# A macaron block on one core: the output weights' first half loaded earlier, to a place of its own, and the second half's products moved ahead of the first latents

### What is the reference?

```python
x = x + 0.5 * ffn(layernorm(x))      # shared expert + top 2 of 8 experts
x = x + attn(layernorm(x))
x = x + 0.5 * ffn(layernorm(x))

def attn(h):                         # 16 heads, DN 128, DR 64, DV 128
    cq = rms_norm(h @ w_qa.T, q_a_ln_w)
    q = (cq @ w_qb.T).reshape(b, s, H, DQ).transpose(0, 2, 1, 3)   # q_pe part rotated
    ckv = h @ w_kva.T                                              # k_pe part rotated
    kv = (rms_norm(ckv[..., :KVLR], kv_a_ln_w) @ w_kvb.T)          # k_nope, v per head
    attn = softmax(causal(q_full @ k_full.T * scale))
    out = (attn @ v).transpose(0, 2, 1, 3).reshape(b, s, H * DV)
    return out @ w_o.T
```

### What does the change do?

The first half of wo (heads 0 to 7) becomes a fifteenth raw part, loaded after the xs load of dispatched tile 22. Its place, wo_first, lies over the place of wvo_l, which is written later; the products read wo_first for the first half. The second half is loaded after the outputs of tile 1, into wo_raw as before, and the load after tile 3 is gone. The second half's products, and ScalarE's and VectorE's copies of them, move out of the first attention round: on TensorE to the point between the down projections and the transposes of the latents of sequence 0, on ScalarE behind the mean squares, on VectorE behind the latents.

```diff
--- before.py
+++ after.py
@@ -41,7 +41,7 @@
 BATCHES = [(0, 5), (5, 11), (11, 16)]
 DOWNS_FIRST = [NT, 10]
 NXS, NY, NYG = 4, 3, 8
-NRAW = 14
+NRAW = 15
 SMALL, NSMALL = {}, 0
 for _n, _w in (("tri8", NE * NE), ("upto8", NE * NE), ("pick", TOPK * NE), ("first_row", NE), ("index", NE),
                ("tiles_at", NT), ("steps", NS), ("token", NT)):
@@ -142,6 +142,11 @@
         wea_raw = sb("wea_raw", [P, NE, HID], c=fold)
         web_raw = sb("web_raw", [P, NE, HID], c=fold)
         fold.close()
+
+        wo_place = ExitStack()
+        sb("before_wo", [P, 4 * NH * P], c=wo_place)
+        wo_first = sb("wo_first", [P, NH // 2, HID], c=wo_place)
+        wo_place.close()
         wq1_h = sb("wq1_h", [P, NH * P], F32R)
         wq1_l = sb("wq1_l", [P, NH * P], F32R)
         wq2 = sb("wq2", [P, NH * P], F32R)
@@ -287,7 +292,7 @@
         v_pads = sem("v_pads")
         sp_again = sem("sp_again")
         sp_a1 = sem("sp_a1")
-        sp_a2 = [sem(f"sp_a2{i}") for i in range(2)]
+        sp_a2 = sem("sp_a2")
         sp_xs = [sem(f"sp_xs{i}") for i in range(NXS)]
         sp_yg = [sem(f"sp_yg{i}") for i in range(NYG)]
         sp_yr = [sem(f"sp_yr{i}") for i in range(2 * TPS)]
@@ -498,6 +503,7 @@
                 raw_parts.append((rot2_raw[64 * i:64 * i + 64, :, :], d["wqbp"][P:QLR]))
             raw_parts.append((kvbv_raw[:, :, 0:64], kv[:, :, 0, :]))
             raw_parts.append((kvbv_raw[:, :, 128:192], kv[:, :, 1, :]))
+            raw_parts.append((wo_first[:, :, :], d["wo"][:, 0:NH // 2, :]))
             assert len(raw_parts) == NRAW
 
             def ffn(f):
@@ -542,10 +548,8 @@
                     sp.wait_ge(v_c, t - 2)
                 place, s_ = first_outputs(t)
                 sp.dma_start(place, yt_v[:, t, :]).then_inc(s_, 16)
-                if t in (1, 3):
-                    half = t // 2
-                    hs = slice(8 * half, 8 * half + 8)
-                    sp.dma_start(wo_raw[:, hs, :], d["wo"][:, hs, :]).then_inc(sp_a2[half], 16)
+                if t == 1:
+                    sp.dma_start(wo_raw[:, NH // 2:NH, :], d["wo"][:, NH // 2:NH, :]).then_inc(sp_a2, 16)
 
             ffn(1)
 
@@ -750,7 +754,7 @@
                 for p in range(2 * q, 2 * q + 2):
                     for e in range(2):
                         last = mm(B[WVO_BANK[q]][:, (p % 2) * HID:(p % 2 + 1) * HID], kvbv_raw[:, p, 64 * e:64 * e + P],
-                                  wo_raw[:, 2 * p + e, :], start=(e == 0), stop=(e == 1))
+                                  (wo_first if p < NH // 4 else wo_raw)[:, 2 * p + e, :], start=(e == 0), stop=(e == 1))
                 last.then_inc(t_w, 1)
 
             def attention():
@@ -855,14 +859,16 @@
                 pe.wait_ge(v_pad, 1)
                 query_weights(0)
                 query_weights(1)
-                pe.wait_ge(sp_a2[0], 16)
                 pe.wait_ge(a_ry, NS)
                 output_weights(0)
                 output_weights(1)
                 transpose_x(0)
                 down_projections(0)
+                pe.wait_ge(sp_a2, 16)
+                pe.wait_ge(v_aw, 7)
+                output_weights(2)
+                output_weights(3)
                 transpose_latents(0)
-                pe.wait_ge(v_aw, 6)
                 for j in range(2):
                     pe.wait_ge(v_at, j + 1)
                     queries(0, 0, j)
@@ -883,12 +889,7 @@
                                 down_projections(b + 1, c)
                             if u == 2 and gi == 3 and not last:
                                 transpose_latents(b + 1)
-                        if first and gi == 0:
-                            pe.wait_ge(sp_a2[1], 16)
-                            output_weights(2)
-                            pe.wait_ge(v_aw, 7)
-                            output_weights(3)
-                        else:
+                        if not (first and gi == 0):
                             head_outputs(c - 1, (gi - 1) % NHG, par if gi else 1 - par)
                         for j in range(2):
                             if end:
@@ -1141,6 +1142,8 @@
                 high_x(0)
                 copy_latents(0)
                 mean_squares(0)
+                high_output_weights(2)
+                high_output_weights(3)
                 high_latents(0, 0)
                 copy_queries(0)
                 high_queries(0, 0)
@@ -1160,10 +1163,7 @@
                         exponentials(c, 0)
                         if gi == 2 and not last:
                             mean_squares(b + 1)
-                        if first and gi == 0:
-                            high_output_weights(2)
-                            high_output_weights(3)
-                        else:
+                        if not (first and gi == 0):
                             high_outputs(c - 1, (gi - 1) % NHG)
                         exponentials(c, 1)
                         if not end:
@@ -1661,6 +1661,8 @@
                 squares_eps(0)
                 combine(0, 3)
                 latents(0, 0)
+                low_output_weights(2)
+                low_output_weights(3)
                 low_latents(0, 0)
                 rotate_queries(0)
                 low_queries(0)
@@ -1686,10 +1688,7 @@
                         reciprocals(c, 0)
                         if gi == 2 and not last:
                             squares_eps(b + 1)
-                        if first and gi == 0:
-                            low_output_weights(2)
-                            low_output_weights(3)
-                        else:
+                        if not (first and gi == 0):
                             low_outputs(c - 1, (gi - 1) % NHG)
                         reciprocals(c, 1)
                         if not end:
```

### Where does the old version spend its time?

How to read it: one execution, slowest core, us unless ns; L and a number is a source line. 1 busy time by engine, 2 the same in 40 slices (tenths; PEclk the granted TensorE clock), 3 DMA queues, 4 the chain that set the end, 5 groups by cost and what they waited for, 6 DMA issues and landing times.

```text
span 804.5 us, 17060 instructions
## 1 busy us (share of the span) xinstructions
PE 687.4 (85%) x4582; PEld 598.8 (74%) x4582; DVE 569.3 (71%) x1737; ACT 460.1 (57%) x1466; POOL 357.0 (44%) x456
## 2 busy tenths in 40 slices
PE   4696959998658979999999999999998986699991
PEld 3686849997546768878787778778887885699981
DVE  5877737777448886879786887878664576477756
ACT  3772226666226656767676776767775641366650
POOL 1754625555113333443454334534441256155546
PEclk9898979999889999999999999999999999799996
DMA  9415528742501100000000000000003224344428
GB/s 320 172 66 208 187 84 239 227 126 81 210 1 39 55 25 1 1 2 1 0 0 0 0 0 0 0 0 0 2 1 127 111 84 152 87 135 128 132 80 302
DMA packets 39095, 68.13 MB, mean 85 GB/s; under 512 B 9793, under 2 KB 27681, under 8 KB 37217
## 3 DMA queue, kind: packets, MB, share of 16 engines
q1 hardware_dynamic: 32208, 48.15, 19.1%
q0 software_dynamic: 6816, 19.15, 6.3%
HBM read 41.85 MB, written 28.63 MB: 88 GB/s over the span
## 4 chain that ended last, share of the span: by engine, by line
PE 37%; issue 25%; POOL 18%; DVE 9%; DMA 5%; ACT 4%; SPq 1%; POOLq 0%; DVEq 0%; ACTq 0%
PE B L435 9%; POOL prob L1828 8%; PE B L437 7%; PE B L436 7%; POOL xs_d L1753 5%; POOL qsb L1822 3%; PE B L672 2%; PE B L825 2%; DVE nmax L1609 2%; PE B L794 1%; DVE B L1608 1%; PE B L752 1%; DMA yg<-yt_d 1%; DMA small<-in_small 1%; PE B L715 1%
## 5 line engine op out<-in xcount | busy, mean ns | idle before, releaser
L1828 POOL TENSOR_TENSOR prob<-prob,rcp 128x512 f32<-128x512 f32 x96 | 98.9, 1041 | 166.8 <-DVE rcp L1614 166.8
L1097 ACT ACTIVATE prob<-B,nmax 128x128 f32<-128x128 f32 (+1 forms) x256 | 106.4, 433 | 38.0 <-DVE nmax L1609 38.0
L1785 POOL DMA_INDIRECT yt_d<-yb,dest x78 | 78.2, 1003 | 86.9 <-ACT yb L1029 77.2
L1753 POOL DMA_INDIRECT xs_d<-xn,slot x64 | 65.6, 1024 | 67.4 <-DVE slot L1328 36.6
L1609 DVE TENSOR_REDUCE nmax<-B 128x2 f32<-128x512 f32 (+1 forms) x96 | 66.4, 692 | 3.3
L1196 DVE TENSOR_TENSOR qtl<-B,qth 128x512 fp32r<-128x512 f32 x32 | 22.1, 690 | 62.5 <-ACT qth L1087 62.5
L435 PE MATMUL B<-we_h,rxh 128*128 x156 | 59.5, 381 | 3.5 <-issue 1.7
L435 PE MATMUL B<-gs_h,xh 128*128 128x352 f32 (+1 forms) x128 | 46.5, 363 | 18.3 <-DVE xl L1196 14.7
L1196 DVE TENSOR_TENSOR rxl<-B,rxh 128x256 fp32r<-128x256 f32 x78 | 33.1, 425 | 39.7 <-ACT rxh L1009 39.3
L825 PE MATMUL B<-ident,prob 128*128 128x128 f32 x384 | 56.5, 275 | 0.3 <-ACT pt L1105 0.3
L1097 ACT ACTIVATION_READ_ACCUMULATOR prob<-B,nmax 128x1 f32 x256 | 55.1, 215 | 0.0
(11 more groups left out here) (235 smaller groups left out, 2396.5 us busy)
## 6 DMA issues: line engine op xcount, KB each, us to landing
xs<-xs_d SPq DMA_DIRECT2D x78, 136.0 KB
yg<-yt_d SPq DMA_DIRECT2D x16, 256.0 KB, 4.4
we_raw<-in_we SPq DMA_DIRECT2D x4, 704.0 KB, 11.1
xs_d<-in_padrows SPq DMA_DIRECT2D x16, 136.0 KB
keep_d<-web SPq DMA_DIRECT2D x2, 1024.0 KB, 10.3
wo_raw<-in_wo SPq DMA_DIRECT2D x2, 1024.0 KB, 8.9
yg_kv<-yt_d SPq DMA_DIRECT2D x8, 256.0 KB, 2.9
web<-keep_d SPq DMA_DIRECT2D x2, 1024.0 KB, 11.2
```

Source lines behind the costliest of these rows:

```text
L1097: last = fn(prob[:, u, i * w:(i + 1) * w], B[u][:, i * w:(i + 1) * w], ACT.Exp, bias=nmax[:, u, i:i + 1], accum_out=rsum[:, u, i:i + 1])
L1753: G.indirect_dma_start(out=xs_d[:, :], out_offset=bass.IndirectOffsetOnAxis(slot[:, t, j:j + 1], 0), in_=xn[:, t, :], in_offset=None).then ...
L1785: G.indirect_dma_start(out=yt_d[:, :], out_offset=bass.IndirectOffsetOnAxis(dest[:, s % 4:s % 4 + 1], 0), in_=yb[:, s % NY, :], in_offset= ...
L1828: G.tensor_tensor(place, place, rcp[:, u, 0:nh].unsqueeze(2).broadcast_to([P, nh, 512 // nh]), ALU.mult).then_inc(g_n, 1)
```

### How fast was the old version?

| | before |
|---|---|
| median of three, us (lowest to highest) | 808.11 (807.18 to 808.77) |
| profiled execution, us | 806.32 |
| its span, us | 804.5 |
| TensorE busy | 687.4 us, 85% |
| VectorE, ScalarE, GpSimd busy | 569.3, 460.1, 357.0 us |
| chain that ended last | TensorE 37%, issue 25%, GpSimd 18%, VectorE 9%, DMA 5%, ScalarE 4% |
| slices 6, 7, 8, 9, 10, 11 (of 0 to 39, 20.1 us each): TensorE busy tenths | 9, 9, 9, 8, 6, 5 |
| same slices: granted clock, tenths | 9, 9, 9, 9, 8, 8 |
| same slices: DMA, GB/s | 239, 227, 126, 81, 210, 1 |
| TensorE idle before the transposes of xs tiles, waiting for their loads | 19.8 us over 78 tiles |

### What was expected?

It took TensorE's serial chain, waiting 6.21 us for the output weights before the first attention round, as the bound. 5.5 + 1.0 + 2.0 - 1.5 - 0.5 = 6.5 us off 808.1 gave 801.6 us, range 798.5 to 806.0.

### Did it help?

New time over old: 0.9967, so close to no change.

| | before | after |
|---|---|---|
| median, us (lowest to highest), 6 runs each | 807.99 (807.18 to 809.70) | 805.25 (803.83 to 805.99) |
| ratio (95% interval) | | 0.9967 (0.9953 to 0.9981) |
| profiled execution, us; its span | 806.32; 804.5 | 805.07; 803.3 |

The kernel became faster by 2.7 us, less than half of the 6.5 us forecast. The two profiled spans differ by only 1.2 us, because the profiled execution of after reached its dispatched tiles 1.4 us later (first transpose of the hidden values at 117.33 against 115.94), ahead of anything that the change touches; over all the profiled executions of this study that point lies between 115.1 and 117.8. So stages are compared here, not moments.

The account below looks back on a forecast made before the run.

Parts of the forecast that it names:

- the price of the extra load: Among the dispatched tiles: the extra megabyte may cost a tile load up to 1 us; the sum takes 0.5 us.
- the clock in the first queries: First queries: a busier TensorE should keep the full clock, gaining about 2.0 us over their ten matmuls.
- the clock behind the work taken out of the first attention round: First attention round: 1.0 us of the removed products' 3.6 us counted as gain, with no clock loss there in the sum.
- the slices before took 227 to 239 GB/s with TensorE at nine tenths: Among the tiles: earlier slices' rate, given beside the claim that the extra megabyte costs a tile load up to 1 us.
- The first term: Before the transposes of x: with the first half loaded among the tiles they start near 214.1, not 219.65; 5.5 us gained.
- The second half's products were forecast to fit: Where TensorE stands 5.09 us for the latents: the second half's products, 3.61 us, fit there, as do the copies.
- The second part: Down projections: after 3 us of idling they may give 1.9 us back through the clock; the sum takes 1.5.
- The first part: First queries: a busier TensorE should keep the full clock for them, about 2.0 us gained.
- The products taken out of the first round: First attention round: they vanish, but GpSimd's scalings still come before its addition, so 1.0 us of 3.6 is gained.
- The four terms: The sum's parts: output weights' wait 5.5, first round 1.0, clock 2.0 less 1.5, extra load minus 0.5 us.
- The strongest way to slower: Tiles: TensorE waits out the megabyte ahead of tile loads, clock falls, queries gain nothing; about 810 us; slower had chance 0.05.

### Why the forecast of 6.5 us was too large

The direction was right, and so was the way that the gain was to come. What failed are three terms of the sum: the price of the extra load, whose cause was wrong too, the clock in the first queries, and the clock behind the work taken out of the first attention round. The kernel became 2.7 us faster because TensorE no longer stands for the output weights (5.4 us won there), and by no more because the extra load among the tiles took 2.4 us back and TensorE's clock fell in the first queries and in the first round, where the sum had it full.

- Main cause of the shortfall: the megabyte among the dispatched tiles cost 2.4 us in the two profiles compared, not the 0.5 that the sum had for it (up to 1 us, for a late tile load). Added alone to the kernel before, that load made it slower, 810.0 us against 807.9. In the changed kernel it wasn't tile loads that came late but stores: the DMA engines were full (share 0.87 to 0.99 from 121 to 153 us before the change), with the new load the stores of two expert outputs took 6.4 and 8.2 us, the three output buffers ran out, ScalarE stood 1.80 and 2.26 us for them, and TensorE stood behind ScalarE. With a fourth output buffer and the same load the tiles lost 0.65 us against the kernel before and the time was 800.4 us; the fourth buffer alone, without the load, gave 806.5 against 807.4. With four buffers on both sides the change is worth some 7.4 us (over two chips, so roughly), about what the forecast had without its term for the load, 7.0.
- How much the load costs differs between executions: in the profiles of four kernels with three buffers and the load at this place, the tiles behind it lost 1.4 to 2.6 us. The fourteen older parts can fill the buffers by themselves: four kernels lost 0.75 to 1.9 us in the three tiles ahead of the new load, the profiled kernel before and the changed one nothing there.
- The step that failed there was "the slices before took 227 to 239 GB/s with TensorE at nine tenths". That TensorE was not held showed only that the buffers still sufficed. Whether there was room stood in the DMA share, and there was next to none.
- The Trainium skill, DMA: Bandwidth & Descriptors, section Queues, rings and completion order, says that each DMA engine goes round the queues that have work, a packet at a time. That stores on GpSimd's queue took 6.4 and 8.2 us beside a queue of loads fits engines that the two queues share; no run here shows the order of packets.
- The first term, 5.5 us for the wait on the output weights, held: the transposes of x came 14.05 us behind the first query weights instead of 19.45, so 5.4 us. They waited for the normalised x, as forecast.
- The second half's products were forecast to fit where TensorE waits for the latents. They do: 3.62 us, and 1.64 us of idling are left.
- The clock was forecast to give 2.0 us in the queries, because a busier TensorE should keep the full clock for them, and to take 1.5 in the down projections, so +0.5. The second part held: the twelve down projections took 3.4 us where 1.9 is their time at full clock, at a granted 0.64 behind 3.29 us of idling (that stage became 1.19 longer). The first part failed: the transposes of the latents and a further 1.00 us of idling stand between the moved products and the queries, and there the clock fell again (0.61 from 229.8 to 233.8). The ten queries took 3.98 us against 4.43, and a longer wait for GpSimd behind them (0.80 us against 0.32) took that back. The 0.91 us that the stage gained lie in the transposes around the queries and their waits. Together the two stages give -0.28.
- The products taken out of the first round were to give 1.0 us there. They did, up to the transposes of the next queries, which start 1.07 us earlier after the first scores. But with nothing to do TensorE had stood 3.80 us, a wait that the sum had no price for; at a granted 0.64 the transposes and what follows them took 1.37 us longer, and the round became 0.30 longer. The next round was 0.76 shorter, so 0.46 over both. That differs between executions: over the two rounds the changed kernel took 25.47 us, and with the load moved later or with the fourth buffer, where these rounds are the same, 26.05 and 24.88.
- With both idle stretches filled by unread products of 3.06 and 3.29 us the kernel took 803.3 us against 805.3 (the intervals overlap); the down projections' stage was 1.49 us shorter and the first round 1.37, of which 0.76 was given back a round later. The Trainium skill, TensorE: Matmul & The Clock Gate, section What's actually happening, has the throttled state as the default, which activity releases; the rows here agree, with the granted 0.64 behind idling and 1.00 behind the fill.

The four terms as measured in one pair of profiles, 5.40 + 0.46 - 0.28 - 2.40, make 3.2 us; the medians differ by 2.7. Of the 3.3 us that the forecast was above this sum, 1.9 are the load, 0.8 the clock and 0.5 the first round. The strongest way to slower that the prediction named had the right place, the megabyte among the tiles, and the wrong carrier: tile loads in place of stores.

What stays open: with the fourth buffer the time fell by 4.9 us, while its stages in one profiled execution, the slowest of four, show 2.6. How often the older loads alone hold up the tiles can't be told from one profile of each kernel; some of the 4.9 us may be theirs, though without the new load the fourth buffer gained only 0.85 us, which its interval doesn't tell from nothing.

### What carries over to other kernels?

Before a load is moved into a busy stage, read the DMA share of that stage, not only whether the compute engines stay busy in it: here a megabyte cost 1.4 to 2.6 us at a share near 1 and 0.5 at a quieter place 14 us later, and what came late was not the load but a store whose buffer was wanted again. Work moved into an engine's waiting time cost nothing here; work taken from a place where it kept TensorE busy came back as a slower clock in what follows, so count the idle stretch that it leaves.

### What did the hardware show that was not expected?

A 128 x 128 float32 product of the identity was recorded as two matmuls and took 0.23 us at full clock (13 of them: 26 records, 3.06 us), while a transpose of the same shape is one record, four of them 0.63 us. And the clock fell without a long unbroken wait ahead of it: between 226.4 and 229.8 us TensorE made the six transposes of the latents (0.88 us) between waits of 1.64 and 1.00 us, and the next 4.0 us were granted 0.61. The same waits stood there in the kernel whose idle stretches were filled by 3.06 and 3.29 us of unread products, and the clock stayed at 1.00 through the queries; in the one with fills twice as long it fell to 0.60. So these waits alone do not tell whether the clock falls.
